# The steady order of TensorE, later weight conversions, and attention and dense in one block

## The diff under test

In the delta rule's steady loop, TensorE's call `project(s, 1)` moves from behind `sum_squares` to directly behind the gate's projection, `sum_decays` moves ahead of the level 4 products, and `turn_v` moves between the two level 4 calls. In the three steps without a back part, four idle products are put ahead of piece 1 and five ahead of the last piece, each group behind a wait. ScalarE's conversions of the next weights (`lead_of_piece`) move from behind `first_tap(s, 2)` to behind `first_tap(s, 4)`.

Ahead of attention the loads of rows get a semaphore for each of the first two heads and one for each later pair, three heads' last rows instead of two and 12 heads' first key rows instead of 16 are loaded before attention begins, and 20 idle products instead of 13 run there. In attention the split of the row maxima moves from VectorE (four operations) to GpSimd (five). The two blocks `attend` and `dense_to_output` become one; the dense products are made group by group within attention's last products, in banks 2 and 3, and the last group's normalisation is cut in two halves. The load of the later experts' weights waits for the last product with the values.

```diff
@@ -991,8 +991,6 @@
                         exp_decays(s)
                     first_tap(s, 2)
-                    for i in splits(s)[:3]:
-                        lead_of_piece(i)
                     if back:
                         scale_z(s)
@@ -1001,6 +999,8 @@
                     first_tap(s, 3)
                     first_tap(s, 4)
+                    for i in splits(s)[:3]:
+                        lead_of_piece(i)
                     if solve:
                         copy_level(s, 6)
@@ -1572,9 +1572,13 @@
                         meet_state(s)
                     project(s, 0)
+                    if not back:
+                        pe.wait_ge(exp_ready.sem, exp_ready.before(s))
+                        idle(7, 4)
                     if back:
                         solve_y(s)
                         project_gate(s)
+                    project(s, 1)
                     if front:
                         turn_k(s)
@@ -1582,15 +1586,13 @@
                     if front:
                         sum_squares(s)
-                    project(s, 1)
+                        sum_decays(s)
                     if solve:
                         multiply_at(s, 4)
                     if front:
-                        sum_decays(s)
+                        turn_v(s)
                     if solve:
                         multiply_tx(s, 4)
-                    if front:
-                        turn_v(s)
                     project(s, 2)
                     if solve:
@@ -1608,6 +1610,9 @@
                     if solve:
                         multiply_tx(s, 6)
+                    if not back:
+                        pe.wait_ge(exp_ready.sem, exp_ready.after(s))
+                        idle(7, 5)
                     project(s, PIECES - 1)
 
@@ -1903,15 +1908,16 @@
         self.mask_cast = tools.sem("he_mask_cast")
         self.lead_in = tools.sem("he_lead_in")
-        self.loaded = [tools.sem(f"he_loaded{i}") for i in range(AH // self.BATCH)]
+        self.loaded = [tools.sem(f"he_loaded{i}") for i in range(self.batch_of(AH - 1) + 1)]
 
     def load_rows(self, queue, h, queries, slots):
 
         m, r = divmod(h, AH // KD)
         rows, parts = (self.qs, self.QX) if queries else (self.ks, self.KX)
-        queue.dma_start(rows[self.LEAD:, h, slots], parts[r * AD:(r + 1) * AD, :, m, slots]).then_inc(self.loaded[h // self.BATCH], 16)
-
-    EARLY = 2
+        queue.dma_start(rows[self.LEAD:, h, slots], parts[r * AD:(r + 1) * AD, :, m, slots]).then_inc(self.loaded[self.batch_of(h)], 16)
+
+    EARLY = 3
+    FIRST_KEYS = 12
 
     def load_last(self, queue, heads):
@@ -1919,8 +1925,13 @@
             self.load_rows(queue, h, False, slice(T // 2, T))
 
-    BATCH = 2
-    LOADS = 3 * BATCH
+    def batch_of(self, h):
+
+        return h if h < 2 else 1 + h // 2
+
+    def heads_of(self, batch):
+
+        return sum(self.batch_of(h) == batch for h in range(AH))
 
 
@@ -1991,7 +2002,7 @@
                 sp.wait_ge(copied, 2)
                 sp.wait_ge(lo_taken, 2)
-                for h in range(AH):
+                for h in range(heads.FIRST_KEYS):
                     heads.load_rows(sp, h, False, cols(0))
                 sp.wait_ge(copied, 4)
@@ -2047,7 +2058,7 @@
                 for j in range(4):
                     values(1, j)
-                idle(7, 13)
+                idle(7, 20)
 
             def on_act(act):
...
@@ -2247,19 +2258,23 @@
         ot_copied, sums_ready, inverted, normalised = sem("ot_copied"), sem("sums_ready"), sem("inverted"), sem("normalised")
         NPC = NC // 2
-
-        with nc.Block() as block:
-            @block.sync
-            def _(sp):
-                heads.load_last(sp, range(heads.EARLY, AH))
+        group_bank = lambda g: bank[0] if g == NG - 1 else bank[6]
+        SPLITS = 5
+
+        if True:
+            def on_sync(sp):
+                heads.load_last(sp, range(heads.EARLY, AH // 2))
+                for h in range(heads.FIRST_KEYS, AH):
+                    heads.load_rows(sp, h, False, slice(0, T // 2))
+                heads.load_last(sp, range(AH // 2, AH))
                 experts.load_first(sp)
 
-            @block.tensor
-            def _(pe):
+            def on_pe(pe):
                 def score(h, i):
                     x = NO * h + i
-                    if i == 0 and h % heads.BATCH == 0:
-                        pe.wait_ge(heads.loaded[h // heads.BATCH], 16 * heads.LOADS)
+                    if i == 0:
+                        batch = heads.batch_of(h)
+                        pe.wait_ge(heads.loaded[batch], 16 * 3 * heads.heads_of(batch))
                     if x >= 2:
                         pe.wait_ge(maxed, x - 1)
...
@@ -2298,14 +2313,16 @@
 
                 def times_values(g, kts):
-                    if kts[0] == 0 and g >= 1:
+                    if kts[0] == 0 and g == NG - 1:
+                        pe.wait_ge(maxed, NO * AH - 1)
+                    elif kts[0] == 0 and g >= 1:
                         pe.wait_ge(ot_copied, g)
                     for kt in kts:
                         first = max(0, kt - OWN_TILES[0])
                         for n in range(GROUP):
                             h = g * GROUP + n
                             pe.wait_ge(exped, NPC * h + kt // 2 + 1)
-                            last = nc.tensor.matmul(bank[6][n * STRIP:(n + 1) * STRIP, first * P:OWN], V[:, kt, h, :],
+                            last = nc.tensor.matmul(group_bank(g)[n * STRIP:(n + 1) * STRIP, first * P:OWN], V[:, kt, h, :],
                                                     PT[h % RINGP][:, kt, first * P:], start=(kt == 0), stop=(kt == NC - 1),
                                                     skip_group_check=True, tile_position=(0, n * STRIP))
@@ -2318,6 +2335,19 @@
                     nc.tensor.matmul(bank[7][:, OWN:2 * OWN], strip_sum[:], OT[:, g % 2, :], start=True, stop=True,
                                      skip_group_check=True).then_inc(sums_ready, 1)
+
+                def dense(g):
+
+                    if g == 0:
+                        pe.wait_ge(maxed, NO * AH)
+                    pe.wait_ge(normalised, g + 1)
+                    for j in range(NO):
+                        if g == NG - 1:
+                            pe.wait_ge(normalised, g + j + 1)
+                        last = nc.tensor.matmul(bank[2 + j][:, 0:D], ON[:, g, j * P:(j + 1) * P], experts.Wdn[:, g, :],
+                                                start=(g == 0), stop=(g == NG - 1))
+                        if g == NG - 1:
+                            last.then_inc(d_ready, 1)
 
                 quarter = lambda n: (2 * n, 2 * n + 1)
@@ -2335,19 +2365,30 @@
                     if h + 1 < AH:
                         turn_max(h + 1, max(0, (h - 1) // GROUP - 1))
+                    if h == AH - 1:
+                        break
                     score_t(h, 2)
                     score_t(h, 3)
                     if h >= GROUP:
                         times_values(h // GROUP - 1, quarter(h % GROUP))
                     if h >= 2 * GROUP and h % GROUP == 0:
                         sum_strips(h // GROUP - 2)
+                times_values(NG - 2, quarter(GROUP - 1))
+                score_t(AH - 1, 2)
+                times_values(NG - 1, quarter(0))
+                score_t(AH - 1, 3)
+                times_values(NG - 1, quarter(1))
+                pe.wait_ge(experts.first_loaded, experts.FIRST_LOADED)
+                dense(0)
+                dense(1)
                 sum_strips(NG - 2)
-                for n in range(GROUP):
-                    times_values(NG - 1, quarter(n))
+                times_values(NG - 1, quarter(2))
+                times_values(NG - 1, quarter(3))
+                dense(2)
                 sum_strips(NG - 1)
-
-            @block.scalar
-            def _(act):
+                dense(3)
+
+            def on_act(act):
                 def copy_max(h):
                     act.wait_ge(max_turned, h + 1)
...
@@ -2381,33 +2422,19 @@
                     if h >= 2 * GROUP and h % GROUP == 0:
                         copy_out(h // GROUP - 2)
+                    if h == AH - 1:
+                        copy_out(NG - 2)
                     exps(h, 3)
-                copy_out(NG - 2)
                 copy_out(NG - 1)
 
-            @block.vector
-            def _(dve):
+            def on_dve(dve):
                 def row_max(h, i):
                     x = NO * h + i
                     dve.wait_ge(scored, x + 1)
                     if h >= 2:
-                        dve.wait_ge(max_split, 4 * (h - 1))
+                        dve.wait_ge(max_split, SPLITS * (h - 2) + 1)
                     nc.vector.reduce_max(mx[:, h % 2, i:i + 1], PS[:, x % 2 * 2:x % 2 * 2 + 2, :].rearrange("p a n -> p (a n)")[:, 0:KEYS[i]],
                                          axis=AX.X).then_inc(maxed, 1)
-
-                def split_max(h):
-
-                    dve.wait_ge(maxed, NO * (h + 1))
```

(89 more changed lines are left out.)

## The program it belongs to

```python
x = x + _layernorm(_L0_attn_ref(_layernorm(x), W_qkv, W_ab, conv_w, A_log, dt_bias, o_norm_w, W_o))
x = x + _layernorm(_L0_ffn_ref(_layernorm(x), gate_w, gate_scale, up_w, up_scale, down_w, down_scale))
x = x + _layernorm(_L1_attn_ref(_layernorm(x), W_qkv, b_qkv, W_dense, b_dense))
x = x + _layernorm(_L1_ffn_ref(_layernorm(x), w_router, we1, we3, we2, ws1, ws3, ws2))

# _L0_attn_ref: qkv = silu(causal depthwise conv of 4 taps (x @ W_qkv)); q, k are l2-normed;
# beta = 2 sigmoid(.), g = -exp(A_log) softplus(. + dt_bias); then over time, for each head:
S = S * exp(g_t); delta = (v_t - k_t S) * beta_t; S = S + k_t delta^T; o_t = q_t S
o = rmsnorm(o * silu(gate)) * o_norm_w @ W_o

# _L1_attn_ref: rotary on 4 of 16 dimensions, causal softmax, then the dense projection
attn = softmax(where(causal, -inf, q k^T / 4)); out = attn v @ W_dense + b_dense
```

## Baseline

| | before |
|---|---|
| time, median of 2 runs | 1040.12 us (1024.89 and 1055.35) |
| the profiled execution's own time | 1028.14 us |
| its span, slowest core | 1025.1 us |
| spans of the 8 cores | 1012.7 to 1025.1 us |
| TensorE matmul busy | 937.2 us (91%) |
| VectorE busy | 688.1 us (67%) |
| ScalarE busy | 668.8 us (65%) |
| GpSimd busy | 504.5 us (49%) |
| mean granted TensorE clock, slowest core | 0.954 |

### Profiler output for the unedited kernel

The page is one execution under the profiler, slowest core; times in us unless marked ns, Lnnn a source line. Parts: engine busy times, 40 slices in busy tenths (PEclk is TensorE's granted clock), DMA queues, the critical chain, the costliest instruction groups (busy, mean ns, idle before and its releaser), DMA issues. The chain is left out here.

```text
span 1025.1 us, 28039 instructions; the slowest of 8 cores (1012.7 to 1025.1 us)
## 1 busy us (share of the span) xinstructions
PE 937.2 (91%) x10150; PEld 763.4 (74%) x10150; DVE 688.1 (67%) x1799; ACT 668.8 (65%) x2005; POOL 504.5 (49%) x1410
## 2 busy tenths in 40 slices
PE   7888999999989999999999999999988889898897
PEld 3566887888878788888888888887776675444686
DVE  4765776777767677777677777776353658786444
ACT  2474788788768878878878878787566343565111
POOL 3546557766655776665678656666641441000100
PEclk9876999999989999999999999998788999899899
DMA  6201222111252211114211121421330301660600
GB/s 178 63 12 36 49 46 70 37 37 36 50 120 50 64 37 37 37 47 132 69 36 37 37 50 36 145 57 37 80 99 1 105 1 21 125 164 1 185 1 10
DMA packets 142704, 62.46 MB, mean 61 GB/s; under 512 B 62183, under 2 KB 137511, under 8 KB 142568
## 3 DMA queue, kind: packets, MB, share of 16 engines
q1 hardware_dynamic: 140120, 59.09, 22.7%
q10 hardware_dynamic: 2448, 1.60, 0.7%
HBM read 45.29 MB, written 11.27 MB: 55 GB/s over the span
## 5 line engine op out<-in xcount | busy, mean ns | idle before, releaser
L1075 DVE SCALAR_TENSOR_TENSOR dr_conv<-PS,dr_cw,dr_conv 128x256 f32<-128x256 f32 x576 | 276.8, 481 | 72.9 <-ACT dr_conv L807 62.2
L1340 PE MATMUL PS<-dr_Xh,dr_Wp 128*128 128x260 f32 x768 | 191.5, 311 | 7.9 <-DVE dr_conv L1075 7.9
L1340 PEld LDWEIGHTS PS<-dr_Xh,dr_Wp 128*128 128x128 f32 x768 | 136.2, 195 | 14.1 <-issue 9.9
L637 POOL TENSOR_TENSOR dr_Db<-dr_Db,dr_Dm 32x14 f32<-32x14 f32 (+6 forms) x448 | 114.2, 255 | 35.1
L633 POOL TENSOR_TENSOR dr_Dm<-dr_Db 32x14 f32<-32x14 f32 (+6 forms) x448 | 112.3, 251 | 30.2
L807 ACT ACTIVATE dr_conv<-PS,dr_cw 128x256 f32<-128x256 f32 x192 | 88.2, 475 | 53.4 <-PE PS L1340 51.5
L1340 PE MATMUL PS<-dr_Xl,dr_Wp 128*128 128x260 f32 x384 | 111.2, 290 | 0.0
L621 POOL TENSOR_TENSOR dr_Qsq<-dr_QK 128x512 f32<-128x512 f32 x32 | 33.3, 1039 | 156.4 <-ACT dr_QK L818 149.3
L223 POOL TENSOR_TENSOR n_rstd<-n_rstd,half 128x4 f32<-128x4 f32 (+1 forms) x6 | 5.8, 975 | 165.6 <-DVE n_rstd L168 165.6
L1340 PEld LDWEIGHTS PS<-dr_Xl,dr_Wp 128*128 128x128 f32 x384 | 75.3, 196 | 0.1
L1408 PE MATMUL PS<-dr_QK 128*128 128x256 f32 x256 | 70.9, 424 | 0.0
(11 more groups left out here) (295 smaller groups left out, 2478.5 us busy)
## 6 DMA issues: line engine op xcount, KB each, us to landing
dr_am<-dr_AM SPq DMA_DIRECT2D x32, 256.0 KB, 2.3
dr_Tm<-dr_t SPq DMA_DIRECT2D x32, 256.0 KB, 3.0
dr_Xm<-dr_x SPq DMA_DIRECT2D x32, 256.0 KB, 3.5
ff_W<-in_L_W_qkv SPq DMA_DIRECT2D x18, 256.0 KB, 5.5
he_ks<-he_KX SPq DMA_DIRECT2D x32, 96.0 KB, 2.7
ex_W_rest<-in_w SPq DMA_DIRECT2D x12, 256.0 KB, 5.1
ff_W<-in_L_W_ab SPq DMA_DIRECT2D x8, 256.0 KB, 4.6
ff_W<-in_L_W_o SPq DMA_DIRECT2D x4, 512.0 KB, 7.4
```

The source lines that it names most:

```text
L637: nc.gpsimd.tensor_tensor(D[:, 0:k, k + 1:], D[:, 0:k, k + 1:], prod, ALU.add).then_inc(base_steps.sem, 1)
L1075: nc.vector.scalar_tensor_tensor(out, src[:, 1 + j:1 + j + 2 * P], cw[:, pair // (NC // 2) % 2, kind, u, j:j + 1], out, ALU.mult, ALU.add) ...
L1340: last = nc.tensor.matmul(bank[g % 2][:, 0:n], w[:, k, kind, u * DK:(u + 1) * DK], x[:, k, at:at + n], start=(i == 0), stop=(i == 3 * KD - 1))
```

## A guess before measuring

TensorE was taken to bound the kernel where most of the change acts; gains of 3 + 1 + 3 + 1.5 + 2.5 + 4.5 = 15.5 us brought 1025 to 1028 us to about 1011 us, range 998 to 1028 us.

## Measured

New time over old: 1.0045, so close to no change.

The changed kernel takes 1031.02 us (median of 17 runs, 1027.20 to 1065.70) beside 1027.27 us for the kernel before (16 runs). The ratio is 1.0045, with a 95% interval of 1.0023 to 1.0066. It is slower by a little under half a per cent, where a gain of 15 us was forecast.

What follows compares the result with a forecast made beforehand.

Steps and rivals of the forecast that it cites:

- moving calls can give back only its gaps: Steady loop: TensorE, busy 231.00 of 240 us, can gain only its gaps, about 23 us over the 29 steps.
- The wait that the change aims at: Steady loop: turned output waits for ScalarE's scaling behind weight conversions, 6.4 us in 9 waits; 3 us gain taken.
- The strongest way to the other side: Attention and steady loop: GpSimd's split and sum_decays' waits cost 39 us, time about 1050 us; slower by over 2%: 0.06.
- The decays' wait for the keys' copy: Steady loop: sum_decays, 3 us behind turn_k, waits for ScalarE's copy of the keys, 0.8 us in each of 29 steps.
- GpSimd's split of the row maxima: Attention: five GpSimd operations outlast VectorE's four and hold the turned maximum back, 1 us in each of 16 heads.
- The idle products: First steps, granted clock 0.82: some 27 added matmuls, about 6 us, may hold the clock up; 3 us net gain.
- The parts behind the loop: From ahead of attention to the end: gains of 1.5 us ahead of attention, 2.5 in it, 4.5 in the last 13.
- The stretch up to the first row maximum: Ahead of attention: TensorE waits 3.3 us for head rows; a semaphore for head 0 alone gives 1.5 us.
- The row maxima: Attention: without the split VectorE has slack, but TensorE, busy 51.08 of 55 us, hardly has; 2.5 us gain.
- From the last maximum to the end: Last 13 us: dense products, 5.25 us on the chain, go three quarters into TensorE's gaps; 4.5 us without the block boundary.

## Afterwards

### Why the prediction was wrong

**The main cause.** The change put 0.72 us of projection (piece 1 of six in a step) ahead of the products that give the output. These feed VectorE's sum and gating, then ScalarE's squares, copies, table load, exponentials and scaling, and then TensorE's transposes. In the kernel before the transposes began 0.15 us behind the end of the scaling, as close as in the changed kernel, where they wait for it; so the chain had no slack, though no wait was listed there in an ordinary step. The step grew from 21.34 to 22.06 us. With that one line moved in the kernel before, the step grew by the same amount and the time rose from 1027.7 to 1044.8 us (ratio 1.0187); with TensorE's whole old order put back in the changed kernel, the time fell from 1031.0 to 1016.1 us. The order cost 14 to 15 us, and the rest of the change gained 10 to 12. With piece 1 alone put back the time was 1022.4 us; the other 6 us belong to the decays and V's transposes, which moved ahead of the level 4 products and cost 0.3 us a step once piece 1 is back behind the output products.

**The step that failed** is "moving calls can give back only its gaps": the prediction bounded what the reordering in the steady loop can gain by TensorE's idle time, took 4 us of gain from it, and never asked what it can lose. TensorE at 231.00 of 240 us busy was read as the only limit. But an engine that is nearly always busy can be one link of a loop in which another engine's chain is just as long, and then the order of its calls matters. Steps 2 to 27 became 10.3 us longer instead of 4 us shorter: the order lost 16.4 us there, and the rest of the change gained 6.1, of which the later weight conversions 5.5. What the prediction needed was in the timeline of the kernel before: in an ordinary step the scaling ended at 390.62 us, and TensorE's transposes began at 390.77.

**The wait that the change aims at**, of the transposes for the scaling, 6.4 us in nine waits, was read rightly in part. Of the nine, six (0.9 us each, steps 3, 4, 11, 12, 19 and 20) stood behind the weight conversions, and three of 0.3 us behind those of the gate. Moving the former gave 0.9 us in each of six steps, 5.5 us, where the prediction took 3. But the same wait then appeared in the ordinary steps, 13.4 us in 25 waits, for another reason.

**The strongest way to the other side** named the wrong links. The decays' wait for the keys' copy, at 0.8 us a step, did not come: moving the decays and V's transposes back in the changed kernel left the step at 22.06 us. GpSimd's split of the row maxima held TensorE 2.9 us in four waits, not 1 us in each of 16 heads. Nothing in it was on the chain of the output.

**The idle products** in the steps without a back part were to give 3 us. The granted clock between 60 and 135 us did rise, from 0.82 to 0.93, and the three steps without a back part took 56.9 us as before. With TensorE's old order put back in the changed kernel they took 56.2 us, a gain of 0.7. Step -1, in which four of them and piece 1 now lie ahead of the keys' transposes, grew from 15.9 to 17.5 us, and step 1 fell from 24.2 to 23.1 us: gain and cost cancel. What the idle products alone give or cost was not run by itself.

**The parts behind the loop** came out near the forecast, in part by luck. The stretch up to the first row maximum gained 1.1 us where 1.5 was taken. The row maxima gained 1.6 us where 2.5 was taken, and the granted clock rose there as well, from 0.91 to 1.00, so the split's own share is not told apart. From the last maximum to the end the gain was 4.0 us where 4.5 was taken: 1.0 up to the dense sum and 2.9 behind it. Of the latter, 1.3 us is that the sum's second half follows 0.36 us behind the first instead of 1.66 us, since its products are done. The rest was in no term of the sum: from the dense sum to the end five cores took 67.5 us and three 69.2, where the kernel before had 70.5 in six and 69.8 to 69.9 in two. Why the cores fall into two groups is open.

### What to carry to other kernels

Before a call is moved ahead of others on the busiest engine, list which of them feed another engine's chain that comes back to this one in the same step, and read from the timeline how long the result lies ready before it is fetched. If that is no longer than where the profile lists a wait (0.15 us here), products put ahead can lengthen the loop by their whole duration, whatever the busy shares say: here by 0.72 us in every ordinary step, and by nothing in the six steps in which TensorE stood waiting ahead of the state products anyway (0.46 to 0.48 us), as ScalarE converted weights first. Work that only fills goes behind the products that start the longest chain. If all engines are a little less busy after a reordering, look for the wait that grew. The Trainium skill (Perfetto Trace Analysis, Optimization Strategies) advises to optimise the engines that block the critical path when the matmul engine waits; here 0.54 us taken from ScalarE's chain gave 0.55 us a step.

### What the hardware showed that was not expected

The same call had another duration by its place: piece 1 took 0.90 us from its first product to the next call's behind the squares, 128x1 products (383.33 to 384.22 us), and ahead of 32x32 tiles, and 0.72 us between the gate's 128x512 products and the keys' transposes (376.43 to 377.15). V's transposes took 0.41 us to the next call ahead of a piece (385.79 to 386.20 in the kernel before), and 0.58 us ahead of 32x32 tiles in the kernel after. So the new order saved 0.17 us of TensorE's own time in one place and lost it in another.

Single steps are some 2 to 6 us longer in some cores. In the kernel after a step took 24.5 to 27.3 us in four cores at step 25 or 26, and in the kernel before 24.2 and 26.4 us in two cores at step 10; one of the stalls, in the trace of core 5 of the kernel after (step 26), lies inside a piece, with no semaphore waited for:

```profile
PEld PS L1340 <- issue: 3.5, 1, 3.5
PE PS L1340 <- issue: 3.4, 1, 3.4
```

Such steps came in other kernels too, most often (seven of eight cores) in the changed kernel with one exponential over all four heads, which at 1017.9 us was among the fastest. I didn't try what causes them.
